# Loading the expert columns of layer 0's gathered blocks for TensorE: one load per block, or one per 13 blocks

## The chip, the cores and the metric

One core of a Trainium2 chip runs the whole program. The metric is the device time of one execution in microseconds (us), lower is better. TensorE (PE) does the matmuls, with its weight loads shown apart (PEld); DVE is VectorE, ACT is ScalarE, POOL is GpSimd, SP is SyncE. PEldq, ACTq, SPq and POOLq are the sequencers of these engines: the part that reads the instruction stream, works on registers, waits on semaphores and hands matmuls and weight loads to the engine behind it.

## What is computed

A two-layer decoder block over 4 sequences of 1024 tokens of width 256. Each layer has a gated cross attention and a gated mixture of experts. The change sits in the experts of layer 0, of which this is the reference (shortened):

```python
logits = x @ router_weight.T                       # 8 experts
top_v, top_i = jax.lax.top_k(softmax(logits), 2)   # 2 of 8 for each token
gu = jnp.einsum('th,eih->eti', x, gate_up_proj)
gate, up = jnp.split(gu, 2, axis=-1)
per_expert = jnp.einsum('eti,ehi->eth', silu(gate) * up, down_proj)
out = jnp.einsum('eth,te->th', per_expert, cw) + sigmoid(x @ w.T) * shared
```

## The kernel before, in words

The expert part of layer 0 is not computed densely. Every token's two rows are scattered into a DRAM table sorted by expert, and the table is read back in blocks of 256 rows that belong to one expert each. How many blocks an expert has depends on the data, so the kernel always runs BLOCKS = 39 of them, and VectorE writes a small table on the chip, `owner_table` (`owntab` in the source, L1290), with one number for each block: the column at which the block's expert begins in the resident weights `wgu_hi`, `wgu_lo`, `wd_hi` and `wd_lo`. A second table, `row_table` (L1298), tells SyncE where each block's rows are.

Every float32 product is made of three matmuls on split operands (`product3`, L1397 to L1399: high by high, high by low, low by high).

TensorE's program for the blocks is software-pipelined by hand. Round s of the loop does, in this order:

- `block_rows(s + 2)`: waits for the DMA that brings the block's rows, and for an earlier block's split rows (`ln_xT`), then 4 transposes (L1504).
- `block_gate_up(s)`: reads the block's column from `owner_table` into a register (L1509), waits (L1510 to L1512), then 12 matmuls against the expert's gate and up weights.
- `block_hidden(s - 1)`: 2 transposes (L1525).
- `block_down(s - 2)`: waits for `lo_ready`, the low half of that block's hidden values, which VectorE writes (L1370), then 6 matmuls against the down weights. It uses the register that round s - 2 loaded.

ScalarE evicts the transposed rows (L1107), makes silu (L1113), the high half of the hidden values (L1120) and half of the output (L1124). VectorE makes the low halves (L1357, L1370), the product (L1363) and the other half of the output (L1375). GpSimd scatters the output rows back with indirect DMAs (L997). SyncE issues the block reads (L908), ring of 12 buffers. A barrier of all engines (L840) closes the stage; layer 1 starts behind it.

The load of L1509 is one call for one value. It comes with a range check, so in the trace each block has three sequencer instructions at L1509: TENSOR_LOAD, FUSED_REGOPS and SEQ_ASSERT. Semaphore waits that stand alone are EVENT_SEMAPHORE instructions of the sequencer; a wait of the helper `want` has line L53.

Of the kernel before, what the change touches and what calls it, by code (L numbers as in the profile page):

```python
# [16 lines left out]
B, L, D = 4, 1024, 256  # L17
# [10 lines left out]
E0, UNITS = 8, 12  # L28
# [3 lines left out]
BLOCKS = T * K0 // (2 * P) + E0 - 1  # L32
# [16 lines left out]
def want(eng, sem, value):  # L49

    if isinstance(value, int) and value <= 0:
        return
    eng.wait_ge(sem, value)  # L53
# [45 lines left out]
def build(nc, io):  # L99
    root = ExitStack()  # L100
    with root:
# [3 lines left out]
        def sb(name, shape, dt=F32, at=root, side="left"):  # L105
            return at.enter_context(nc.sbuf_tensor(name, shape, dt, side=side))
# [582 lines left out]
        with two:  # L689
# [58 lines left out]
            owntab = sb("owner_table", [1, BLOCKS], I32, at=two)  # L748
# [39 lines left out]
            scat_end = [SCAT[g] + 32 * sum(s // 2 % 6 == g for s in range(BLOCKS)) for g in range(6)]  # L788

            FIRST_SCORES = BLOCKS - 10  # L790
            DENSE_PARTS = 2 * (CHUNKS - 1)

            def block_part(s, phase):

                q = DENSE_PARTS + s // 4
                return q if s % 4 == phase and q < PIECES else None
# [4 lines left out]
            def x_rows(s):  # L801
                return rows0[:, 2 * (s % NX):2 * (s % NX) + 2, :]
# [4 lines left out]
            def of_block(buf, s):  # L807
                at = s // 2 % 2 * 2 * P
                return buf[:, s % 2, :, at:at + 2 * P]
# [30 lines left out]
            with nc.Block() as block:  # L840
                @block.sync
                def _(sp):
                    def load_part(q):

                        if q < 2:
                            sp.wait_ge(w_lo_ready, 2)
                            sp.wait_ge(wd_lo_ready, 1)
                        else:
                            sp.wait_ge(part_out[q % 2], POUT + 32 * dmas(q - 2))
                        for src, dst in parts(q, wqk_d, vwo_d, staged(q, True)):  # L850
                            sp.dma_start(dst, src).then_inc(part_in[q % 2], 16)
# [10 lines left out]
                    def clear(c):  # L862
                        sp.dma_start(slots_v[:, c, :, :], bass.AP(zrow[:].tensor, 0, [[ROW, P], [0, RS], [1, ROW]]))\
                          .then_inc(cleared, 16)
                        sp.dma_start(acc_v[:, c, :, :], bass.AP(zrow[:].tensor, 0, [[ROW, P], [0, RA], [1, D]]))\
                          .then_inc(cleared, 16)
# [12 lines left out]
                    for c in range(CHUNKS):  # L879
# [3 lines left out]
                        if c < CHUNKS - 1:  # L883
                            clear(c)
                        if 2 * c < DENSE_PARTS:
                            load_part(2 * c)
# [13 lines left out]
                    for s in range(BLOCKS + 4):  # L900
# [9 lines left out]
                        if s == BLOCKS // 2 + 2:  # L910
                            clear(CHUNKS - 1)
                        if s == FIRST_SCORES:
                            sp.wait_ge(down_mm, U0)
# [479 lines left out]
                def _(pe):  # L1393
                    def product3(to, a_hi, a_lo, b_hi, b_lo, start, stop):


                        pe.matmul(to, a_hi, b_hi, start=start, stop=False)  # L1397
                        pe.matmul(to, a_hi, b_lo, start=False, stop=False)  # L1398
                        return pe.matmul(to, a_lo, b_hi, start=False, stop=stop)  # L1399
# [96 lines left out]

                    owners = {}

                    def block_rows(s):
                        pe.wait_ge(in_x[s % NX], XIN[s % NX] + 16 * (s // NX + 1))  # L1500
                        want(pe, ln_xT, XT + s - 1 if s > 1 else 0)
                        for b in range(2):
                            for k in range(KD):
                                last = pe.transpose(bank[:, s % 2, (k * 2 + b) * P:(k * 2 + b + 1) * P],  # L1504
                                                    x_rows(s)[:, b, k * P:(k + 1) * P], ident[:])
                        last.then_inc(ln_T, 1)

                    def block_gate_up(s):
                        owners[s] = pe.value_load(owntab[0:1, s:s + 1], min_val=0, max_val=(E0 - 1) * D)  # L1509
                        pe.wait_ge(ln_xT, XT + s + 1)  # L1510
                        pe.wait_ge(sg_ready, U0 + s - 1)
                        pe.wait_ge(prod_ready, U0 + s - 1)  # L1512
                        parts = [[w[:, k, bass.ds(owners[s], 2 * P)] for w in (wgu_hi, wgu_lo)] for k in range(KD)]
                        for b in range(2):
                            tok = slice(b * P, (b + 1) * P)
                            for k in range(KD):
                                last = product3(bank[:, 4 + s % 2, b * 2 * P:(b + 1) * 2 * P], of_block(x_hi, s)[:, k, tok],
                                                of_block(x_lo, s)[:, k, tok], *parts[k], k == 0, k == KD - 1)
                        last.then_inc(gate_mm, 1)

                    def block_hidden(s):
                        pe.wait_ge(prod_ready, U0 + s + 1)
                        pe.wait_ge(lo_ready, U0 + s - 1)
                        for b in range(2):
                            last = pe.transpose(bank[:, 6 + s % 2, b * P:(b + 1) * P], prod0[:, s % 2, b * P:(b + 1) * P], ident[:])  # L1525
                        last.then_inc(hT_mm, 1)

                    def block_down(s):
                        pe.wait_ge(lo_ready, U0 + s + 1)
                        want(pe, y_act, YA + s - 1 if s > 1 else 0)  # L1530
                        want(pe, y_dve, YD + s - 1 if s > 1 else 0)
                        hi, lo = (w[:, bass.ds(owners[s], D)] for w in (wd_hi, wd_lo))
                        for b in range(2):
                            tok = slice(b * P, (b + 1) * P)
                            last = product3(bank[:, 2 + s % 2, b * D:(b + 1) * D], act_hi[:, s % 2, tok], act_lo[:, s % 2, tok],
                                            hi, lo, True, True)
                        last.then_inc(down_mm, 1)

                    pe.wait_ge(table_ready, TABLE + 2)
                    pe.wait_ge(w_lo_ready, 2 + E0)  # L1540
                    block_rows(0)
                    block_rows(1)
                    for s in range(BLOCKS + 2):
                        if s == 2:
                            pe.wait_ge(chunk_added, CHUNKS)
                        if s + 2 < BLOCKS:
                            block_rows(s + 2)
                        if s < BLOCKS:
                            block_gate_up(s)
                        if 1 <= s <= BLOCKS:  # L1550
                            block_hidden(s - 1)
                        if s >= 2:
                            block_down(s - 2)
# [831 lines left out]
```

## Time and profile before

| what | value |
|---|---|
| median of 3 runs | 1028.01 us |
| lowest and highest run | 1018.74 and 1030.43 us |
| span of the profiled execution | 1055.6 us (no other time is listed for that execution) |
| PE busy in the span | 895.3 us (85%) |
| granted TensorE clock, mean | 0.924 of full speed |
| gathered blocks of layer 0 | about 365 to 516 us of the span |

The profile shows one execution, taken by the hardware profiler. Its span is 27.6 us above the median of the runs. Times in the rows are microseconds from the start of the span. In the windows view PEclk is the granted clock as a share of full speed: 1.00 is 2.4 GHz and 0.50 is 1.2 GHz. The end of a matmul is modelled, so the start of one matmul to the start of the next says more than its duration. Idle time stands in brackets behind an instruction, with what ended it; "issue" means that the profile shows nothing that the engine waited for.

### The profile page before, as it was taken

What the parts mean: (1) busy time and instruction counts of PE and PEld (TensorE: products, weight loads), DVE (VectorE), ACT (ScalarE), POOL (GpSimd) and SP (SyncE); (2) the same over time, 40 slices, a digit from 0 to 9 for tenths busy, and PEclk for the clock granted to TensorE, in tenths of its full rate; (3) what the DMA queues carried; (4) which work ended last, traced back from release to release, by engine and by line L of the source; (5) the groups of instructions that cost most, each with busy time, mean ns of one, the idle gap of its engine ahead of it and who ended that gap; (6) DMA issues with size and microseconds to landing.
All of it is one profiled execution on the core that took longest, in us unless ns stands there. A gap on an engine that the chain in (4) does not pass through costs nothing. (4 is left out here: it accounts for less than half of the span.)

```text
span 1055.6 us, 18563 instructions
## 1 busy us (share of the span) xinstructions
PE 895.3 (85%) x5465; PEld 753.2 (71%) x5465; DVE 648.2 (61%) x2128; ACT 495.7 (47%) x1781; POOL 551.9 (52%) x634
## 2 busy tenths in 40 slices
PE   4998768999998598888459899999999978999940
PEld 3563447888887488787358799999999966888720
DVE  4603034787787555464258889999999963444441
ACT  1313663444442244454257667877887741222200
POOL 1400122576677135455546866666666653877861
PEclk8978988999999798899779999999999979999985
DMA  9621875589889667986298944514426204899688
GB/s 307 201 94 51 247 209 142 129 250 253 267 237 272 209 209 220 252 300 216 96 227 206 247 122 170 177 65 152 117 66 197 85 14 115 156 222 246 80 201 162
DMA packets 157812, 189.70 MB, mean 180 GB/s; under 512 B 16035, under 2 KB 137017, under 8 KB 157714
## 3 DMA queue, kind: packets, MB, share of 16 engines
q1 hardware_dynamic: 109810, 121.87, 39.9%
q0 software_dynamic: 30720, 46.46, 20.5%
q10 hardware_dynamic: 17184, 20.19, 5.7%
q8 instruction: 46, 0.75, 0.3%
q14 instruction: 52, 0.43, 0.1%
HBM read 96.19 MB, written 103.63 MB: 189 GB/s over the span
## 5 line engine op out<-in xcount | busy, mean ns | idle before, releaser
L1875 POOL DMA_INDIRECT slots_d<-rows,place x128 | 133.4, 1042 | 65.7 <-DVE place L2095 34.5
L1934 ACT ACTIVATE att<-bank,mx 128x77 f32<-128x77 f32 x512 | 160.9, 360 | 1.2 <-DVE mx L2011 1.1
L997 POOL DMA_INDIRECT y_d<-rows x78 | 77.6, 995 | 96.3 <-DVE rows L1375 71.5
L1934 ACT ACTIVATION_READ_ACCUMULATOR att<-bank,mx 128x1 f32 x512 | 123.6, 241 | 0.0
L957 POOL DMA_INDIRECT slots_d<-rows,place x64 | 63.9, 998 | 19.0 <-issue 18.8
L1397 PE MATMUL bank<-wd_hi,act_hi 128*128 128x256 f32 (+1 forms) x206 | 68.5, 332 | 2.7 <-DVE act_lo L1370 1.4
L1889 POOL DMA_INDIRECT acc_d<-expert_out,target_rows x32 | 49.6, 1551 | 26.2 <-issue 25.4
L1399 PE MATMUL bank<-wd_hi,act_lo 128*128 128x256 f32 (+1 forms) x206 | 60.1, 292 | 0.0
L1398 PE MATMUL bank<-wd_lo,act_hi 128*128 128x256 f32 (+1 forms) x206 | 60.0, 291 | 0.0
L2011 DVE TENSOR_REDUCE mx<-bank 128x6 f32<-128x462 f32 (+1 forms) x96 | 55.3, 576 | 5.6 <-PE bank L2195 5.2
L1889 POOL DMA_INDIRECT result<-expert_out,target_rows x32 | 49.5, 1547 | 16.9 <-DMA result<-expert_out,target_rows 8.1
L951 POOL TENSOR_TENSOR act_lo<-prod,act_hi 128x512 fp32r<-128x512 f32 x28 | 36.7, 1312 | 38.3 <-ACT act_hi L1033 38.0
L2026 DVE TENSOR_TENSOR attT_lo<-bank,attT_hi 128x512 fp32r<-128x512 f32 (+2 forms) x128 | 55.8, 478 | 0.9 <-ACT attT_hi L1924 0.4
L1397 PE MATMUL bank<-x_hi,first_scores 128*128 128x512 f32 x128 | 52.9, 414 | 0.0
L1909 ACT ACTIVATE xa<-x_res,shift_a,rstd_a 128x255 f32<-128x255 f32 x32 | 19.4, 608 | 71.3 <-POOL shift_a L1842 71.3
L2038 DVE TENSOR_TENSOR att<-att,den 128x924 f32<-128x924 f32 x64 | 51.2, 800 | 2.4
L2232 PE MATMUL bank<-ident,att 128*128 128x128 f32 x320 | 50.9, 273 | 1.9 <-DVE att L2038 0.9
L1398 PE MATMUL bank<-x_lo,first_scores 128*128 128x512 f32 x128 | 51.9, 405 | 0.0
L1399 PE MATMUL bank<-x_hi,first_scores 128*128 128x512 f32 x128 | 51.7, 404 | 0.0
L1397 PE MATMUL bank<-wgu_hi,x_hi 128*128 x156 | 49.2, 316 | 2.5 <-issue 2.0
L1397 PEld LDWEIGHTS bank<-wd_hi,act_hi 128*128 128x128 f32 x206 | 41.4, 201 | 9.8 <-issue 7.7
L1921 ACT ACTIVATE attT_hi<-bank 128x512 fp32r<-128x512 f32 x64 | 39.0, 610 | 17.6 <-PE bank L2232 17.6
(322 smaller groups left out, 2998.2 us busy)
## 6 DMA issues: line engine op xcount, KB each, us to landing
rows<-slots_d SPq DMA_DIRECT2D x39, 260.0 KB
slots_d<-zrow SPq DMA_DIRECT2D x8, 1168.0 KB
expert_rows<-slots_d SPq DMA_DIRECT2D x32, 292.0 KB
expert_gate_up<-in_wgu SPq DMA_DIRECT2D x28, 256.0 KB
x_res<-y_d POOLq DMA_DIRECT2D x14, 512.0 KB
wqk_d<-wqk SPq DMA_DIRECT2D x32, 154.0 KB
vwo_d<-vwo SPq DMA_DIRECT2D x16, 308.0 KB
x_res<-in_x SPq DMA_DIRECT2D x8, 512.0 KB
```

The source lines that it names most:

```text
L957: pool.indirect_dma_start(slots0_d, bass.IndirectOffsetOnAxis(ap=place0[:, c % 3, i:i + 1], axis=0), rows_of(c)[:, i, :], None, bounds_che ...
L997: pool.indirect_dma_start(y0_d, bass.IndirectOffsetOnAxis(ap=x_rows(s)[:, b, D:D + 1].bitcast(I32), axis=0), y_rows(s, b), None, bounds_ch ...
L1397: pe.matmul(to, a_hi, b_hi, start=start, stop=False)
L1398: pe.matmul(to, a_hi, b_lo, start=False, stop=False)
L1399: return pe.matmul(to, a_lo, b_hi, start=False, stop=stop)
L1875: pool.indirect_dma_start(slots_d, bass.IndirectOffsetOnAxis(ap=place[:, n % 3, k:k + 1], axis=0), rows[:, n % 3, :], None, bounds_check=S ...
L1889: pool.indirect_dma_start(total, bass.IndirectOffsetOnAxis(ap=target[:, e % NY, b:b + 1], axis=0), y[:, e % NY, b, :], None, bounds_check= ...
L1934: last = act.activation(att[:, par, h * S:(h + 1) * S], bank[:, a, i * S:(i + 1) * S], ACT.Exp, scale=-1.0, bias=mx[:, par, h:h + 1], accu ...
L2011: dve.tensor_reduce(mx[:, par, h:h + count], e, AX.X, ALU.min).then_inc(mx_ready, 1)
L2026: last = dve.tensor_tensor(attT_lo[0:p1, cols], bank[0:p1, 3 + g % 2, at:at + w * P], attT_hi[0:p1, cols].bitcast(F32), ALU.subtract)
L2038: return dve.tensor_tensor(heads, heads, over, ALU.mult)
L2232: last = pe.transpose(bank[0:w, 3 + g % 2, (j % 4) * P:(j % 4 + 1) * P], att[:, par, j * P:j * P + w], ident[:])
```

## The change

`block_gate_up` no longer loads its block's column. A new function `load_owners(s)` reads the columns of up to 13 blocks from `owner_table` with one call for several values, each with the same range as before. It is called three times: ahead of `block_rows(0)`, behind the waits for the table and the weights, and at the head of rounds 13 and 26, ahead of `block_rows(s + 2)`. The waits, the matmuls and their order, and the other engines' programs stay.

```diff
+            OWNERS = 13
...
+                    def load_owners(s):
+                        group = range(s, min(s + OWNERS, BLOCKS))
+                        _, values = nc.values_load_multi_w_load_instructions(
+                            owntab[0:1, group.start:group.stop], engines=[mybir.EngineType.PE], min_val=0, max_val=(E0 - 1) * D)
+                        owners.update(zip(group, values))
+
                     def block_gate_up(s):
-                        owners[s] = pe.value_load(owntab[0:1, s:s + 1], min_val=0, max_val=(E0 - 1) * D)
                         pe.wait_ge(ln_xT, XT + s + 1)
...
                     pe.wait_ge(table_ready, TABLE + 2)
                     pe.wait_ge(w_lo_ready, 2 + E0)
+                    load_owners(0)
                     block_rows(0)
                     block_rows(1)
                     for s in range(BLOCKS + 2):
                         if s == 2:
                             pe.wait_ge(chunk_added, CHUNKS)
+                        if s and s % OWNERS == 0:
+                            load_owners(s)
                         if s + 2 < BLOCKS:
                             block_rows(s + 2)
```

## Rows read from the trace of the kernel before

**Rows 1.** Windows: length, PE, PEld, DVE, ACT, POOL busy (instructions), clock, DMA, GB/s.

```profile
366.30:507.00 140.70, 121.00 (x900) 114.03 (x901) 75.70 (x156) 65.94 (x156) 68.24 (x69) 0.92 0.80 242
...
460.90:464.30 3.40, 3.40 (x19) 3.40 (x18) 2.04 (x5) 1.17 (x4) 2.62 (x3) 0.50 1.03 395
464.40:467.80 3.40, 3.40 (x32) 3.40 (x31) 1.56 (x4) 2.45 (x7) 1.88 (x3) 1.00 1.02 389
...
499.70:503.10 3.40, 3.40 (x28) 3.22 (x29) 3.40 (x7) 2.18 (x7) 1.63 (x2) 1.00 0.20 68
```

**Rows 2.** Waits of PE between 369 and 507 us: total, times, longest.

```profile
PE bank L1525 <- DVE prod L1363: 10.4, 6, 3.6
PE bank L1397 <- issue: 2.0, 4, 0.7
```

**Rows 3.** Timeline of POOL at the stage's end.

```profile
527.97 0.10 POOL L1846 MEMSET xa<- 128x2 f32 x1 [5.45 <-POOLq L840]
```

**Rows 4.** Line L1509, all blocks: ns min/median/max, first and last start.

```profile
L1509 PEldq TENSOR_LOAD <-owner_table x39: 297/362/1300, 369.1 to 505.2; - x39
L1509 PEldq FUSED_REGOPS  x39: 151/151/165, 369.6 to 505.8; - x39
L1509 PEldq SEQ_ASSERT  x39: 18/18/28, 369.9 to 506.0; - x39
```

**Rows 5.** Lines L1397 (ALU_OP), L53, L1509 and L1512, 411.4 to 412.7 us.

```profile
L1397 PEldq ALU_OP  x1: 32/32/32, 411.5 to 411.5; - x1
...
L53 PEldq EVENT_SEMAPHORE  x1: 51/51/51, 411.8 to 411.8; - x1
...
L1509 PEldq TENSOR_LOAD <-owner_table x1: 302/302/302, 411.9 to 411.9; - x1
L1509 PEldq FUSED_REGOPS  x1: 151/151/151, 412.3 to 412.3; - x1
L1509 PEldq SEQ_ASSERT  x1: 18/18/18, 412.5 to 412.5; - x1
...
L1512 PEldq EVENT_SEMAPHORE  x1: 51/51/51, 412.6 to 412.6; - x1
```

**Rows 6.** Timeline of PE, 411.4 to 412.6 us (round 12's end).

```profile
411.62 0.36 PE L1397 MATMUL bank<-wd_hi,act_hi 128*128 x1 [0.35 <-DVE act_lo L1370]
...
412.41 0.38 PE L1504 MATMUL bank<-ident,rows 128*128 128x128 f32 x2
```

**Rows 7.** Line L1509 at 462.0 to 463.6, then the timeline of PE to 465.1 us.

```profile
L1509 PEldq TENSOR_LOAD <-owner_table x1: 449/449/449, 462.8 to 462.8; - x1
...
462.10 0.41 PE L1397 MATMUL bank<-wgu_hi,x_hi 128*128 x1
...
465.08 0.27 PE L1504 MATMUL bank<-ident,rows 128*128 128x128 f32 x1
```

**Rows 8.** Line L1509 at 473.0 to 475.1, and three gate matmuls in the timeline of PE.

```profile
L1509 PEldq TENSOR_LOAD <-owner_table x1: 1300/1300/1300, 473.2 to 473.2; - x1
...
475.00 0.38 PE L1397 MATMUL bank<-wgu_hi,x_hi 128*128 x1 [0.72 <-issue]
...
416.46 0.38 PE L1397 MATMUL bank<-wgu_hi,x_hi 128*128 x1 [0.37 <-issue]
...
492.99 0.38 PE L1397 MATMUL bank<-wgu_hi,x_hi 128*128 x1 [0.26 <-issue]
```

**Rows 9.** Timelines of DVE and PE ahead of the first block.

```profile
358.39 0.42 DVE L1252 TENSOR_TENSOR wd_lo<-expert_down,wd_hi 128x256 fp32r<-128x256 f32 x1
...
365.02 0.79 PE L1504 MATMUL bank<-ident,rows 128*128 128x128 f32 x4 [2.49 <-DMA rows<-slots_d]
...
369.06 1.11 PE L1504 MATMUL bank<-ident,rows 128*128 128x128 f32 x4 [1.60 <-DMA rows<-slots_d]
```

**Rows 10.** Timeline of PE: idle times before two hidden transposes.

```profile
459.57 0.44 PE L1525 MATMUL bank<-ident,prod 128*128 128x128 f32 x2 [2.77 <-DVE prod L1363]
...
499.66 0.44 PE L1525 MATMUL bank<-ident,prod 128*128 128x128 f32 x2 [2.02 <-DVE prod L1363]
```

## The prediction, made before the changed kernel ran

> **What bounds the kernel now.** I began with the page's clock and busy digits and with its list of costliest groups, and then looked only at the stretch that the change touches. The windows view gives it: from 366.3 to 507.0 us PE is busy 121.0 of 140.7 us, far more than DVE (75.7), POOL (68.2) or ACT (65.9), at a granted clock of 0.92 [rows 1]. So PE carries this stage. The stage is closed by a barrier: layer 1's first instruction on POOL starts at 527.97, released by that barrier's line, L840 [rows 3]. What PE loses in the middle of the stage therefore reaches the end, unless something else was late anyway; nothing of layer 1 can start earlier to make up for it.
>
> Next the waits of PE in that stretch. The largest is the hidden transposes' wait for VectorE's product, 10.4 us in 6 times; the waits of the gate and down matmuls that the profile puts down to nothing ("issue") are 2.0 us in 4 times [rows 2]. Only the second kind can come from the register loads.
>
> Then line L1509 by itself. Each of the 39 loads takes 297 to 1300 ns, median 362, followed by a register operation of 151 ns and an assertion of 18 ns [rows 4]. These are the sequencer's, not the array's. In one block they start at 411.9, 412.3 and 412.5 us and the next instruction follows at 412.6 [rows 5]: about 0.4 us for the load with its turnaround, and 0.3 us for one value's check. While this went on PE never stopped: it had a down matmul at 411.62 and transposes from 412.41 on, already handed over [rows 6]. So the load usually costs nothing, because the sequencer is ahead of the array.
>
> **The change part by part.** *Removed: 39 single loads.* What each costs is what the array waits behind it. The worst load (1300 ns at 473.2) has an idle gap of 0.72 us before the gate matmul at 475.00; two others have gaps of 0.37 and 0.26 us [rows 8]. I looked at the first gate matmul behind each of the 39 loads and found no further gap that no other engine explains. The sum is 0.72 + 0.37 + 0.26 = 1.35 us, taken as a gain of 1.4 us. Bounds: nothing below; above, all of the 2.0 us of "issue" before gate and down matmuls [rows 2], and more in a rival below. The cover of the other 36 loads is the work already handed over, and with the loads gone nothing else is late in their place: the next thing the sequencer meets is the same semaphore waits.
>
> *Added: three bursts.* One call for 13 values still has 13 range checks, and now they stand in a row. I take one load (0.4 us) and 13 checks of 0.3 us: 0.4 + 3.9 = 4.3 us of sequencer time in one piece. A load for 13 words does not stand in this trace. From below, the burst is 0.4 us if the checks went away or were merged; from above it is 13 times load and check, 13 x 0.7 = 9.1 us. I take 4.3, since the check is the same call's and each value has one today.
>
> *The first burst* stands behind the wait for the weights and ahead of the first block's rows. The last weights are split at 358.39 + 0.42 = 358.8 us, and the rows of the first block arrive by DMA just before 365.02 [rows 9]. The burst ends at 358.8 + 4.3 = 363.1, before the rows are there: it costs nothing. Even at 9.1 us (367.9) most of it lies ahead of the third block's rows, which come at 369.06 [rows 9]; that would cost some 1.5 us.
>
> *The second and third bursts* stand at the head of rounds 13 and 26, ahead of that round's transposes. Queued behind each on the sequencer are the 4 transposes, 12 gate matmuls, 2 hidden transposes and 6 down matmuls of the round; ACT and DVE wait for these, then POOL. How far the sequencer is ahead there decides. It cannot be far, because the down matmuls of the round before wait for `lo_ready` in the sequencer: their register operation starts at 411.5 us and the first of them runs at 411.62 [rows 5, 6]. For round 13 the burst could start at 411.8, when the wait of L53 is met now [rows 5], and the array has work until the transposes at 412.41 [rows 6]: 0.6 us of cover. The burst ends at 411.8 + 4.3 = 416.1; with 0.2 us for the next wait and weight load the transposes start at 416.3 instead of 412.4, a gap of 3.9 us. For round 26 the burst could start at about 462.1, ahead of the load now at 462.8, and the down matmuls end where the transposes start, at 465.08 [rows 7]: 3.0 us of cover, in a stretch at the low clock. The gap is 462.1 + 4.3 + 0.2 - 465.1 = 1.5 us. Together 5.4 us. Bounds: with 3.0 us of cover at both, 2 x 1.5 = 3.0; with 0.6 at both, 7.8.
>
> *The clock.* After the gap of 2.77 us at 459.57 the granted clock is 0.50 from 460.9 to 464.3, and PE starts 19 matmuls there against 32 in the 3.4 us that follow at 1.00 [rows 10, 1]: that is 1.2 GHz in place of 2.4 GHz, and (32 - 19) / 32 x 3.4 = 1.4 us lost. After the gap of 2.02 us at 499.66 the clock stayed at 1.00 to 503.1, so not each gap has this price [rows 10, 1]. I take it for both bursts, 2.8 us; bounds 0 and 2.8 here.
>
> *Sum.* 5.4 + 2.8 - 1.4 = +6.8 us against the profiled execution's own time, its span of 1055.6 us, so 1062.4. The span is 27.6 us above the median of the runs, and I carry the difference over unchanged: 1028.0 + 6.8, about 1035 us, 0.7% slower. A measurement of this kernel can tell about 1% from no change, or 10.3 us, so this is "no change" on the slow side. Own range: 3.0 + 0 - 2.0 = +1 to 7.8 + 2.8 - 0 = +10.6, that is 1029 to 1039.
>
> *A rule that speaks for a smaller cost.* The rows above show the sequencer 0.6 and 3.0 us ahead at the two places. The Trainium skill (TensorE: Matmul & The Clock Gate, the table ahead of "What a matmul computes") gives TensorE an engine queue of 64 instructions. As an estimate from that page, 32 pairs of weight load and matmul at 0.12 us each would be 3.8 us, which would leave 0.7 us uncovered of each burst and a sum near zero, some 1028 us. The rows do not show the queue filled that far at these places.
>
> **The rivals.** *A: the bursts are covered.* If TensorE has several microseconds of work handed over when a burst begins, or if the 13 checks are merged to about one, only the gain is left: 1028.0 - 1.4 = 1026.6 us, not slower than before. For it: in round 26 the cover was 3.0 us, and no more loads hold the sequencer back in between. Against: the `lo_ready` wait stops the sequencer in every round [rows 5]. It decides where the burst is under about 1 us, or the lead over 4. (The queue depth cited above is the page's rule for this case.) Chance 0.23.
>
> *B: the load is not one but thirteen* (the change doesn't do what it says). Then each burst is 9.1 us: gaps of 411.8 + 9.1 + 0.2 - 412.4 = 8.7 and 462.1 + 9.1 + 0.2 - 465.1 = 6.3 us, the clock 2.8, the first burst 1.5, less 1.4: +17.9, so 1046 us. It is slower by over 1% from bursts of about 6 us on. For it: no row shows a load of more than one word, and the check has one register operation for each value. Against: the call names one slice of the table. Chance 0.14.
>
> *C: the loads do more harm than their gaps show.* If the sequencer's lost 0.7 us or more a block also sets off some of the other stalls, then the 2.0 us of "issue" and, say, a half of the 10.4 us of waits for the product [rows 2] go as well, and the bursts hide as in A: 1028.0 - 2.0 - 5.2 = 1020.8 us. Against: the product waits for ACT, and ACT's own gaps there have no link to L1509. Chance 0.10.
>
> **How the numbers follow.** The forecast has 0.53, A 0.23, B 0.14, C 0.10. Slower by over 1% (above 1038.3): most of B and about a fifth of the forecast's cases, 0.25. Faster by over 1% (below 1017.7): a part of C, 0.06. Within 1%: 0.69. The runs of the same kernel spread from 1018.7 to 1030.4, which is in these shares. The range takes in C's 1021 and ends just short of B, 1021 to 1044.
>
> **What would show it.** In the changed profile: 3 TENSOR_LOADs at one line of `load_owners`, each followed by 13 pairs of FUSED_REGOPS and SEQ_ASSERT over some 4 us; a PE gap of 2 to 4 us before the row transposes of rounds 13 and 26, put down to "issue" or to the sequencer; a clock of 0.50 behind at least one; and no more gaps like the one at 475.00. The forecast is wrong if those two gaps are missing, if there are 13 loads in a burst, or if PE's end of the stage moves by something other than the two gaps and their clock.

## The result and the profile after

The changed kernel takes 1036.6 us (median of 4 runs, 1034.7 to 1043.5) against 1026.4 us for the kernel before in the same comparison (4 runs): a ratio of 1.0134, 95% interval 1.009 to 1.0178. Run again beside more runs of the kernel before, it had 1.0111 (1.0075 to 1.0147). It is slower by a little over 1%; the prediction had 1035 us and the same direction.

The profiled execution of the changed kernel has a span of 1032.9 us, close to its runs. The one from which I predicted had 1055.6 us where its runs had a median of 1028, so it was an unusual execution. A second profile of the kernel before (run `before_again` below) has 1018.9 us. Comparisons of waits are therefore made with that second one.

First the line that replaces L1509, over the whole stage and then load by load (what answers to [rows 4]):

```profile
L1502 PEldq FUSED_REGOPS  x39: 146/146/165, 357.6 to 456.4; - x39
L1502 PEldq SEQ_ASSERT  x39: 18/18/24, 357.8 to 456.6; - x39
L1502 PEldq TENSOR_LOAD <-owner_table x3: 2973/6087/8798, 354.6 to 444.1; - x3
...
L1502 PEldq TENSOR_LOAD <-owner_table x1: 2973/2973/2973, 354.6 to 354.6; - x1
...
L1502 PEldq TENSOR_LOAD <-owner_table x1: 6087/6087/6087, 397.9 to 397.9; - x1
...
L1502 PEldq TENSOR_LOAD <-owner_table x1: 8798/8798/8798, 444.1 to 444.1; - x1
```

There are three loads, as the change says, and 39 checks. (A word is one int32 value of the table.) But a load of 13 words takes 3.0, 6.1 and 8.8 us, where a load of one word took 0.36 us in the median. The next lines are the timeline of PE around the three loads (what answers to [rows 6, 7 and 9]):

```profile
361.34 1.11 PE L1511 MATMUL bank<-ident,rows 128*128 128x128 f32 x4 [5.24 <-issue]
...
399.47 0.28 PE L1400 MATMUL bank<-wd_hi,act_lo 128*128 x1
407.90 1.09 PE L1511 MATMUL bank<-ident,rows 128*128 128x128 f32 x4 [8.16 <-issue]
...
446.03 0.28 PE L1400 MATMUL bank<-wd_hi,act_lo 128*128 x1
456.78 1.09 PE L1511 MATMUL bank<-ident,rows 128*128 128x128 f32 x4 [10.47 <-issue]
```

The reader sees the last down matmul, then nothing until the burst is over, then the row transposes of rounds 13 and 26. These two gaps are 8.2 and 10.5 us long. Now all waits of PE in the stage, in the changed kernel (355 to 505 us; answers to [rows 2]):

```profile
PE bank L1511 <- issue: 23.9, 3, 10.5
PE bank L1398 <- DVE act_lo L1371: 0.7, 1, 0.7
PE bank L1531 <- DVE prod L1364: 0.4, 1, 0.4
PE bank L1511 <- DMA rows<-slots_d: 0.3, 1, 0.3
```

and in the second profile of the kernel before (355 to 490 us):

```profile
PE bank L1504 <- DMA rows<-slots_d: 8.9, 3, 4.1
PE bank L1525 <- DVE prod L1363: 1.1, 1, 1.1
PE bank L1397 <- DVE act_lo L1370: 0.7, 1, 0.7
PE bank L1397 <- issue: 0.6, 2, 0.5
```

The waits named "issue" rise from 0.6 to 23.9 us; 5.2 us of them stand at the stage's start, ahead of the first transposes at 361.34, and the rest is the two gaps. The waits for block rows fall from 8.9 to 0.3 us. Of the 8.9 us, 5.1 stand at the stage's start, where PE now waits behind the first burst instead; one wait of 3.8 us stands in the rounds, and in the changed kernel it is gone:

```profile
360.13 1.09 PE L1504 MATMUL bank<-ident,rows 128*128 128x128 f32 x4 [4.08 <-DMA rows<-slots_d]
...
424.55 1.11 PE L1504 MATMUL bank<-ident,rows 128*128 128x128 f32 x4 [3.84 <-DMA rows<-slots_d]
```

All the listed waits together rise from 11.3 to 25.3 us, by 14.0 us. The busy time of PE over the stage hardly moves, as the two windows show (changed kernel first, then the second profile of the kernel before; columns as in [rows 1]):

```profile
355.00:505.00 150.00, 117.02 (x946) 114.58 (x944) 83.15 (x171) 73.10 (x166) 79.21 (x78) 0.89 0.80 247
```

```profile
355.00:490.00 135.00, 116.42 (x945) 113.19 (x944) 83.21 (x171) 72.81 (x166) 78.10 (x78) 0.93 0.87 274
```

That adds 117.02 - 116.42 = 0.6 us, so +14.6 us. The instruction behind the barrier (answers to [rows 3]) starts later by 510.56 - 495.39 = 15.2 us, and the table was ready at 346.4 us in both. So all but 0.6 us of the stage's loss is accounted for in these two executions. It is more than the 10.2 us between the medians of the runs; a second profile of the changed kernel (`after_again`, at the end of the experiments) lies closer to them. First the changed kernel, then the second profile of the kernel before:

```profile
510.56 0.10 POOL L1855 MEMSET xa<- 128x2 f32 x1 [5.45 <-POOLq L841]
```

```profile
495.39 0.10 POOL L1846 MEMSET xa<- 128x2 f32 x1 [5.45 <-POOLq L840]
```

### The profile page after: what moved, and what is told of

It is laid out like the page before. It is cut to its first block and busy times, and to the rows that moved or that the text cites. A ratio compares the mean times of both kernels' runs of the same rounds, so it can differ in the third digit from the quotient of the medians.

```text
span 1032.9 us, 18527 instructions
## 1 busy us (share of the span) xinstructions
PE 882.4 (85%) x5465; PEld 747.3 (72%) x5465; DVE 648.7 (63%) x2128; ACT 496.7 (48%) x1781; POOL 553.2 (54%) x634
## 5 line engine op out<-in xcount | busy, mean ns | idle before, releaser
L1943 ACT ACTIVATION_READ_ACCUMULATOR att<-bank,mx 128x1 f32 x512 | 120.8, 236 | 0.0
L1398 PE MATMUL bank<-wd_hi,act_hi 128*128 128x256 f32 (+1 forms) x206 | 66.3, 322 | 1.3 <-DVE act_lo L1371 0.7
L1399 PE MATMUL bank<-wd_lo,act_hi 128*128 128x256 f32 (+1 forms) x206 | 58.3, 283 | 0.0
L1398 PE MATMUL bank<-x_hi,first_scores 128*128 128x512 f32 x128 | 53.5, 418 | 0.0
L1358 DVE TENSOR_TENSOR x_lo<-bank,x_hi 128x512 fp32r<-128x512 f32 x39 | 26.9, 689 | 41.9 <-ACT x_hi L1108 41.5
L1399 PE MATMUL bank<-x_lo,first_scores 128*128 128x512 f32 x128 | 52.2, 408 | 0.0
L403 POOL TENSOR_SCALAR wqT<-wqT 128x255 f32<-128x255 f32 x8 | 7.5, 942 | 77.9 <-DMA wo<-in_wo 77.9
L1398 PE MATMUL bank<-wgu_hi,x_hi 128*128 x156 | 48.2, 309 | 0.0
```

Source lines behind the costliest of these rows:

```text
L1943: last = act.activation(att[:, par, h * S:(h + 1) * S], bank[:, a, i * S:(i + 1) * S], ACT.Exp, scale=-1.0, bias=mx[:, par, h:h + 1], accu ...
```

## The experiments

The theory in hand was W: a load of 13 words is read a word at a time, and its gaps are the loss. Rivals were the 13 checks (K), the place of the load (P), a fixed price of any longer load (F, later H), and ScalarE's long stalls in the first profile (S).

**A second profile of the kernel before** (`before_again`, no edit).

> The kernel before, unchanged, for a second profile. Theory W (a load of 13 words is read a word at a time, 3 to 9 us, and its gaps in rounds 13 and 26 are the loss): a ratio of 1.00 within 0.5%, a span near 1027 us and a block stage (first block transposes to the first instruction behind the barrier) of 135 to 150 us, shorter by some 10 us than the 149 us of the changed kernel plus or minus; the 19 us of ScalarE's waits named 'remote' in the first profile mostly gone. Rival S (ScalarE's long stalls belong to the kernel before, and the change hides its gaps behind them): the stage is again 160 us or more, with 15 us or more of those waits.

Measured: ratio 0.9993 (0.9964 to 1.0022). The waits of PE are in the fence above; no wait of ScalarE in the stage is named "remote", and the prediction's largest item, the wait for VectorE's product, is 1.1 us in place of 10.4 [rows 2]. Rival S is out: those stalls are not part of every execution of the kernel before. The stage from the first block's transposes to the barrier was 135.3 us (360.1 to 495.4) and in the changed kernel 149.2 us.

**The changed kernel without range checks** (`nocheck13`): the burst is the load alone.

```diff
-    ..., engines=[mybir.EngineType.PE], min_val=0, max_val=(E0 - 1) * D)
+    ..., engines=[mybir.EngineType.PE], min_val=0, max_val=(E0 - 1) * D,
+    skip_runtime_bounds_check_because="...")
```

> The changed kernel without the 39 range checks (values as before). Theory W: the loads of 13 words stay at 3 to 9 us, each gap in rounds 13 and 26 falls by 13 x 0.28 = 3.6 us, so about 7 us come back: 1029 to 1031 us, still 3 to 5 us over the kernel before. Rival K (the 13 checks are the loss, the load overlaps): the gaps fall under 1 us and the time equals the kernel before, 1026 us.

Measured: 1026.4 us against 1021.7, ratio 1.0038 (1.0011 to 1.0064). The loads are 3.6, 6.9 and 6.1 us, and in rounds 13 and 26 there is still a gap:

```profile
408.46 0.87 PE L1512 MATMUL bank<-ident,rows 128*128 128x128 f32 x3 [5.26 <-issue]
...
450.53 0.88 PE L1512 MATMUL bank<-ident,rows 128*128 128x128 f32 x3 [3.99 <-issue]
```

The time is 4.7 us over the kernel before, as W said. The gaps left are those of the loads; the checks were worth the rest, so both parts of the burst are real. Rival K, that the checks are all of it, is out.

**Groups of 4** (`own4`) and **groups of 1 with the new call and the new place** (`own1`, the same edit with OWNERS = 1).

```diff
-            OWNERS = 13
+            OWNERS = 4
...
-                        if s and s % OWNERS == 0:
+                        if 0 < s < BLOCKS and s % OWNERS == 0:
```

> Groups of 4 in place of 13: ten loads, nine of them in the rounds. Theory W (cost by the word): a load takes 0.3 + 3 x 0.23 = 1.0 us in quiet and up to 2.7 us beside DMA; with 4 checks of 0.28 us the burst is 2.1 to 3.8 us, of which 0.5 to 3 us are covered: gaps of 0.5 to 2 us in most of the nine rounds, 5 to 14 us in all, 1031 to 1040 us. Rival F (a load has a cost of its own, whatever its words): loads of 4 words take 3 to 9 us as well, nine gaps of 3 us or more, 1050 us or more.

> Groups of 1 with the new call: the load is back to one word per block, but stands ahead of the round's transposes, where the changed kernel has it. Theory W: loads of 0.3 to 1.3 us as in the kernel before, and 0.28 us of check, nearly covered by the 0.5 to 3 us handed over: 1025 to 1031 us, a few gaps under 1 us. Rival P (the place ahead of the transposes is the loss, not the size): as slow as the changed kernel, 1036 us or more.

Measured: 0.9992 (0.9967 to 1.0018) and 0.9995 (0.9968 to 1.0021), both the same as the kernel before. So the place ahead of the transposes is not the loss (rival P is out). And W failed on its own number: the ten loads of 4 words took hardly more than one word,

```profile
L1502 PEldq TENSOR_LOAD <-owner_table x10: 328/355/922, 356.0 to 472.2; - x10
```

a median of 355 ns, not 1.0 us and more; F, with 3 to 9 us for each, failed with it. In the same nine rounds (4, 8 and so on to 36) the one-word loads of `own1` had a median of 322 ns and the four-word loads of `own4` 348 ns. Cost by the word could not be the whole rule. The next theory, U, was that up to four words in one aligned group of four are one read, and that any longer or misaligned load goes word by word.

**A ladder of load sizes.** The first attempt (`ladder`) put loads of 1 to 13 words, without checks and with unused values, into the kernel before.

> The kernel before plus loads of 1, 2, 3 ... 13 words from the head of the table, without checks and unused: once ahead of the first block's transposes, once at round 20 beside DMA; at round 30 loads of 4 and once of 8 words that begin at word 3. Theory U (up to four words in one aligned group of four are one read, a longer or misaligned load is read word by word): 0.3 us for 1 to 4 words, then about 0.23 us a word, 1.2 us for 5 and 3.0 us for 13 in the first place, two to three times that at round 20; the loads that begin at word 3 take 0.9 us or more. Rival H (a slow path with a fixed price beyond some count): all loads beyond the count take 3 us in the first place, whatever their words. Rival G (one read of 0.3 us per group of four): 0.3, 0.6, 0.9 and 1.2 us for 4, 8, 12 and 13 words.

Measured: nothing of the question. Its trace has the 39 loads of the kernel before and no others, so the unused loads had been left out of the program; its one time, 1026.1 us, lies within the spread of the kernel before. The second attempt (`ladder_kept`) kept the range checks, which use the values:

```diff
+                    def ladder(sizes, at=0):
+                        for n in sizes:
+                            nc.values_load_multi_w_load_instructions(
+                                owntab[0:1, at:at + n], engines=[mybir.EngineType.PE], min_val=0, max_val=(E0 - 1) * D)
...
                     pe.wait_ge(w_lo_ready, 2 + E0)
+                    ladder(range(1, 14))
                     block_rows(0)
...
+                        if s == 20:
+                            ladder(range(1, 14))
+                        if s == 30:
+                            ladder([2, 4, 8, 13], 3)
+                        if s == 37:
+                            ladder([13, 13])
```

> The kernel before plus loads whose values are range-checked and otherwise unused: 1, 2, 3 ... 13 words from the head of the table ahead of the first block's transposes and again at the head of round 20; 2, 4, 8 and 13 words that begin at word 3 in round 30; twice 13 words in round 37. Theory U (up to four words in one aligned group of four are one read of 0.3 us or more, a longer or misaligned load is read word by word): 1 to 4 words 0.3 to 0.9 us; from 5 words on a step to 1.2 us and then 0.23 us or more for each further word; from word 3, even 2 words take over 0.45 us. Rival H (a fixed price beyond some count): 3 us or more for all loads beyond the count. Rival G (one read per group of four): 13 words in 1.2 us where 4 take 0.3. The time of the whole is longer by some 80 us and decides nothing.

Measured, one load a line, in the first place with 4, 5, 8, 9, 12 and 13 words from word 0 (the first three loads there, of 1 to 3 words, were much longer than the same loads elsewhere, and are taken up below); then in round 20 with 3, 4 and 10 words from word 0; then in round 30 with 2, 4, 8 and 13 words from word 3; then in round 37 twice 13 words from word 0:

```profile
L1501 PEldq TENSOR_LOAD <-owner_table x1: 346/346/346, 361.4 to 361.4; - x1
...
L1501 PEldq TENSOR_LOAD <-owner_table x1: 606/606/606, 362.9 to 362.9; - x1
...
L1501 PEldq TENSOR_LOAD <-owner_table x1: 600/600/600, 370.7 to 370.7; - x1
...
L1501 PEldq TENSOR_LOAD <-owner_table x1: 854/854/854, 373.7 to 373.7; - x1
...
L1501 PEldq TENSOR_LOAD <-owner_table x1: 852/852/852, 385.8 to 385.8; - x1
...
L1501 PEldq TENSOR_LOAD <-owner_table x1: 1107/1107/1107, 390.2 to 390.2; - x1
...
L1501 PEldq TENSOR_LOAD <-owner_table x1: 836/836/836, 455.8 to 455.8; - x1
...
L1501 PEldq TENSOR_LOAD <-owner_table x1: 436/436/436, 457.6 to 457.6; - x1
...
L1501 PEldq TENSOR_LOAD <-owner_table x1: 1078/1078/1078, 474.3 to 474.3; - x1
...
L1501 PEldq TENSOR_LOAD <-owner_table x1: 538/538/538, 521.0 to 521.0; - x1
...
L1501 PEldq TENSOR_LOAD <-owner_table x1: 1196/1196/1196, 522.2 to 522.2; - x1
...
L1501 PEldq TENSOR_LOAD <-owner_table x1: 2227/2227/2227, 524.6 to 524.6; - x1
...
L1501 PEldq TENSOR_LOAD <-owner_table x1: 3104/3104/3104, 529.3 to 529.3; - x1
...
L1501 PEldq TENSOR_LOAD <-owner_table x1: 2530/2530/2530, 555.6 to 555.6; - x1
...
L1501 PEldq TENSOR_LOAD <-owner_table x1: 1113/1113/1113, 562.0 to 562.0; - x1
```

From word 0, a whole group of four words costs 0.25 us (346, 600, 852 ns for 4, 8, 12), and a word left over costs the same 0.25 us by itself (606 for 5, 854 for 9, 1107 for 13). Round 20 repeats it: its loads of 6 to 13 words are within 8 ns of those of the first place, and 3 words took longer than 4 (836 and 436 ns); only its load of 5 words was far off, 1480 ns. From word 3, all words are read one by one: 13 words take 3104 ns, 0.24 us each, though whole groups lie among them. So U was right for misaligned loads and rival G for aligned ones; H, a fixed price, is out.

The last two lines are the same load, 13 words from word 0: 2.5 us and 1.1 us. The windows of the two (columns as in [rows 1]) differ in what ran beside them:

```profile
555.50:558.20 2.70, 1.97 (x17) 1.76 (x16) 1.13 (x3) 1.51 (x4) 2.09 (x3) 1.00 0.95 305
561.90:563.20 1.30, 0.00 (x0) 0.00 (x0) 0.00 (x0) 0.00 (x0) 0.69 (x1) 0.50 0.32 113
```

But the DMA share alone does not make a load slow. In two other windows of this run no other engine was busy; the first holds the load of 3 words in the first place, which took 2489 ns, the second the load of 10 words in round 20, which took 1078 ns, as in the first place at a share of 0.05 (1079 ns):

```profile
358.00:360.50 2.50, 0.00 (x0) 0.00 (x0) 0.00 (x0) 0.00 (x0) 0.00 (x0) 0.54 1.01 310
...
474.30:475.38 1.08, 0.00 (x0) 0.00 (x0) 0.00 (x0) 0.00 (x0) 0.00 (x0) 0.50 1.05 433
```

In the changed kernel the second and third loads begin at words 13 and 26, both off the border of four, and run at DMA shares of 1.00 and 1.03:

```profile
397.90:404.00 6.10, 1.84 (x16) 1.64 (x15) 1.99 (x5) 1.73 (x4) 4.50 (x5) 1.00 1.00 325
444.10:452.90 8.80, 2.21 (x19) 2.00 (x18) 2.39 (x5) 2.07 (x5) 5.59 (x6) 0.75 1.03 411
```

Thirteen reads in 6.1 and 8.8 us are 0.47 and 0.68 us each, two to three times the 0.24 us of the ladder. What slows a single read is open: neither the DMA share nor the work of the other engines explains it by itself. The ladder tried word 3 as the only start off the border; that words 13 and 26 behave as word 3 does is taken over from it.

**Groups of 3** (`own3`) and **groups of 8** (`own8`), edits as for `own4`.

> Groups of 3 from words 0, 3, 6 and so on: of each four groups, those from word 3 and 6 (of 12) lie across a border of four words, those from 0 and 9 do not. Theory U: the loads at rounds 9, 12, 21, 24, 33 and 36 take 0.32 to 0.9 us, those at 3, 6, 15, 18, 27 and 30 take 0.69 us and up to 2 us beside DMA; gaps under 1 us, ratio 1.000 to 1.004. Rival C (the count alone decides): no difference between the two kinds.

> Groups of 8: five loads, at rounds 8, 16, 24, 32 and the start, each of two whole groups of four words. Theory U: 8 x 0.23 = 1.8 us in quiet and up to 5.4 us beside DMA, with 2.3 us of checks, gaps of 2 to 6 us in four rounds, ratio 1.006 to 1.015. Rival G (a read per group of four): 0.6 us and 2.3 us of checks, gaps under 2 us, ratio under 1.004.

Measured: ratio 1.0040 (1.001 to 1.0069) and 1.0018 (0.9988 to 1.0047). Groups of 8, two whole groups of four, took 0.6 to 1.7 us; the fastest is rival G's 0.6 us. Groups of 3, whose longest gap was 2.7 us and not under 1 us, were no faster from word 0 than from word 3: the fastest took 0.78 us from either kind of place, three reads of 0.25 us. Three words are less than a group, so each is read by itself wherever it lies, which U had wrong. What stood out instead were the loads of rounds 9, 21 and 33; here those of rounds 6, 9 and 21:

```profile
L1502 PEldq TENSOR_LOAD <-owner_table x1: 951/951/951, 376.6 to 376.6; - x1
...
L1502 PEldq TENSOR_LOAD <-owner_table x1: 2491/2491/2491, 385.4 to 385.4; - x1
...
L1502 PEldq TENSOR_LOAD <-owner_table x1: 3607/3607/3607, 427.8 to 427.8; - x1
```

These rounds leave 1 when divided by four, as round 13 does, and once in four rounds SyncE loads a piece of other weights (`load_part` by `block_part(s - 4, 1)`). That the piece's transfer is what slows them was not tried. Their loads also begin one word behind a border of four; but single words are slow in such rounds too. In `own1` they took 0.65 us in the mean in the rounds that leave 1 and 0.70 in those that leave 2, against 0.37 us in those that divide by four. So the loads of `own4` stand where a load is short, and those of the changed kernel, in rounds 13 and 26, where it is long.

One comparison leaves the rounds out. Ahead of the first transposes the first load of every run was slow: 1 word took 0.79 us (`own1`), 4 words 0.82 (`own4`), 8 words 1.71 (`own8`), 3 words 2.26 (`own3`) and 13 words from word 0 took 2.97 (the changed kernel) to 3.57 us (`nocheck13`). Counted as the ladder counts, these are 1, 1, 2, 3 and 4 reads, at 0.74 to 0.89 us each.

**Groups of 12 in pieces of 4** (`pieces12`): the burst that was forecast, with loads that are cheap.

```diff
-            OWNERS = 13
+            OWNERS = 12
...
-                        group = range(s, min(s + OWNERS, BLOCKS))
-                        _, values = ...
+                        for at in range(s, min(s + OWNERS, BLOCKS), 4):
+                            group = range(at, min(at + 4, BLOCKS))
+                            _, values = ...
```

> Groups of 12, each read by three loads of 4 words, checks as before: ten loads in four bursts, three of them at the heads of rounds 12, 24 and 36. Theory U: the loads take 0.33 to 0.9 us, the burst is 3 x 0.4 + 12 x 0.28 = 4.6 us, about the burst that was forecast; gaps of 2 to 4 us in the three rounds, 6 to 12 us in all with the clock, 1024 to 1031 us where the kernel before has 1021.7. Rival N (gaps are taken back later in the stage, since groups of 4 cost nothing): 1022 us in spite of the gaps.

Measured: 1025.8 us against 1021.3, ratio 1.0039 (1.0011 to 1.0066). The gaps before the transposes of rounds 12 and 24 are of the size forecast for the change:

```profile
400.59 0.30 PE L1512 MATMUL bank<-ident,rows 128*128 128x128 f32 x1 [3.24 <-issue]
...
443.09 0.45 PE L1512 MATMUL bank<-ident,rows 128*128 128x128 f32 x1 [4.33 <-issue]
```

Together 7.6 us, and the time rises by 4.5. Some of the gap is again taken back: the wait for rows in the middle of the rounds, 3.8 us in the second profile of the kernel before, is 1.4 us here. Rival N, that all of it is taken back, is out, since the interval lies above 1.

**The burst ahead of the down matmuls' wait** (`burst_early`).

```diff
-                        if s and s % OWNERS == 0:
-                            load_owners(s)
...
                             block_hidden(s - 1)
+                        if s + 1 < BLOCKS and (s + 1) % OWNERS == 0:
+                            load_owners(s + 1)
                         if s >= 2:
                             block_down(s - 2)
```

> The changed kernel with its second and third burst ahead of the down matmuls' wait for the low half, at the end of rounds 12 and 25, in place of the head of rounds 13 and 26. Theory U: the same loads of 13 words, 3 to 9 us and 3.7 us of checks; up to 2 us more of the burst is covered by the gate matmuls, but the 6 down matmuls now stand behind it, 0.7 us less: the gaps stay at 5 to 10 us, ratio 1.007 to 1.013. Rival Q (the sequencer's lead ahead of that wait is large and decides): gaps under 3 us, ratio under 1.004.

Measured: 1.0146 (1.0109 to 1.0182), a little above the 1.013 expected at most, which its interval includes, with gaps of 9.45 and 10.79 us ahead of the down matmuls. The place gives no cover worth the name for a burst of 11 us; rival Q is out.

**All columns at the start, without checks** (`all_at_start`), meant as a version to beat the kernel before: `pieces12` with OWNERS = 40 and the checks left out.

> All 39 columns by ten loads of up to 4 words ahead of the first block's transposes, without range checks; no load in the rounds. Theory U: ten loads of 0.33 to 0.9 us end while the first rows are still on their way, so nothing is lost there and the gaps behind single loads (0.7 us in the second profile of the kernel before) are gone: a ratio of 0.998 to 1.000 to the kernel before. If the register loads cost the kernel before more than its gaps show: below 0.995.

Measured: 1.0034 (1.0011 to 1.0056), slower, not faster. The ten loads took 0.33 to 1.47 us each there, 8 us in all, and the first transposes waited longer (6.8 us, to 363.84) than for the rows in the kernel before (4.1 us, to 360.13). A wait for rows of 10.0 us later in the stage was longer than the kernel before's 3.8 us; why is open. No version here is faster than the kernel before.

**The changed kernel again** (`after_again`, no edit).

> The changed kernel once more, beside the runs of the kernel before that the others share: ratio 1.009 to 1.018, loads of 13 words at 2.9 to 3.6 us in the first place and 6 to 9 us in rounds 13 and 26.

Measured: 1.0111, in the range; the loads took 3.2, 7.3 and 3.9 us. The third is shorter than expected, so the same load at the same place varies by over a factor of two (3.9 and 8.8 us), at nearly the same DMA share:

```profile
449.20:453.10 3.90, 2.13 (x19) 1.93 (x17) 2.31 (x5) 1.99 (x5) 2.99 (x4) 1.00 1.02 385
```

The two gaps are 9.4 and 5.6 us here. From the table's being ready (349.9 us) to the barrier's release (510.15) the stage takes 160.3 us, against 149.0 us in the second profile of the kernel before: +11.3 us, close to the +10.2 and +9.8 us of the medians.

## Why the prediction was right, and what in it was wrong

- **Direction and size.** +6.8 us was forecast; the medians differ by +10.2 us, at the upper end of the forecast's own range (+1 to +10.6), and the two intervals are 0.8% to 1.8%. So the slowdown is a little over the 1% within which it was expected to stay. The mechanism is the one forecast: the sequencer runs out of lead behind a burst, and PE stands before the row transposes of rounds 13 and 26. That the number came near is in part luck, as the next points show.
- **"One load (0.4 us) and 13 checks of 0.3 us."** The checks were right: in round 13 the 13 of them begin between 404.1 and 407.5 us, 0.28 us apart. The load term is the step that failed. It was priced like a load of one word, and it measured 6.1 and 8.8 us, and 7.3 and 3.9 us in `after_again`. By the ladder's rule the words from 13 and from 26 are read one by one, and each read was longer than the ladder's; why it was is open. `nocheck13` shows the share that is left without checks.
- **The gaps**, forecast 3.9 and 1.5 us, were 8.2 and 10.5. The cover was about right in sum: the bursts began at 397.9 and 444.1 us and the last down matmuls at 399.47 and 446.03, so 1.7 and 2.0 us with the last matmul's step, against 0.6 and 3.0.
- **Why the time then rose by less than 19 us.** The prediction said that what PE loses in the middle reaches the end, unless something else was late anyway. Something was: the wait of 3.8 us for block rows at 424.55 is gone. In the profile that I read, PE waited in the rounds for VectorE's product instead [rows 2], so this credit was not in the sum. It is gone in all four profiles with a gap of over 5 us ahead of it (both of the changed kernel, `nocheck13` and `burst_early`), 1.4 us in `pieces12` behind a gap of 3.2 us, and 4.8 to 10.0 us in `own1`, `own4`, `own8` and `all_at_start`, where no gap ahead of it in the rounds is over 1.7 us. That the row reads catch up while PE stands is the reading that fits; it was not tried by itself. The gaps were 13.2 us over the forecast in the first profile, and 9.6 us in `after_again`; this credit and the smaller terms below took back only a part.
- **The clock term** of 2.8 us was right for the two gaps: behind them the granted clock is 0.56 and 0.50, with 19 and 16 matmuls in 3.4 us. By the prediction's own working (32 at 1.00) that is 1.4 + 1.7 = 3.1 us. But PE's busy time rose by only 0.6 us, for the wait of 3.8 us that went away had such a stretch behind it too, with 15 matmuls. First the changed kernel, then the second profile of the kernel before:

```profile
407.90:411.30 3.40, 3.40 (x19) 3.40 (x19) 0.69 (x1) 0.60 (x1) 0.00 (x0) 0.56 0.99 337
456.80:460.20 3.40, 3.40 (x16) 3.40 (x17) 0.69 (x1) 0.60 (x1) 0.00 (x0) 0.50 1.00 321
```

```profile
424.60:428.00 3.40, 3.38 (x15) 2.98 (x16) 0.69 (x1) 0.60 (x1) 0.25 (x1) 0.50 1.05 398
```

- **The first burst "costs nothing".** Nearly: the first transposes started at 361.34 behind the burst, against 360.13 behind the rows in the kernel before.
- **The removed loads**, forecast at 1.4 us, are worth at most the 0.6 us of "issue" in the second profile. `own4`, with 10 loads in place of 39, puts it within 0.4% of nothing. The upper bound of 2.0 us was read too low in its own profile: it is the "issue" of L1397 alone, and L1398 and L1399, lines of the same gate and down matmuls, had 1.2 us more.
- **The rivals.** A (covered) did not come: the lead was 1.7 and 2.0 us, not over 4. C (the loads do more harm) did not come either. B named the wrong form, 13 loads, but the right kind of cost: there is one instruction that reads 13 times. Its bursts of 9.1 us compare with 9.8 (397.9 to 407.7) and 12.5 us (444.1 to 456.6) measured. Its 1046 us was too high although its bursts were too short: it too lacked the credit, and the stage rose by 11.3 to 15.2 us where B's sum has 17.9.
- **The signs named.** The three loads, the 13 checks behind each and the low clock came. The gaps were not 2 to 4 us but 8.2 and 10.5, and PE's end of the stage moved by something other than the two gaps and their clock, the wait for rows; the prediction had named this as a sign that it is wrong.
- **Carrying the difference over from one profile** was a risk that the page showed: a span 27.6 us above the median. A wait of 10.4 us on which rival C rested was not there in the second profile.

## What to carry to other kernels

A register load that hides behind queued matmuls cost nothing here, and gathering many into one saved nothing; what counts is the longest time for which the sequencer hands over no work, against the lead that it has at that place. If several values are loaded at once, the list is best cut into aligned groups of four words, with the checks spread over the rounds: groups of 4 cost as little as single loads here, while 13 cost about 1%. (The groups of 4 also stood in rounds where single loads were short.) Before pricing a stall's removal or arrival, look at a second profiled execution, above all when the first one's span is far from the median.

## What was not expected of the hardware

- One TENSOR_LOAD on TensorE's sequencer: 346 ns for 4 aligned words, 600 for 8, 852 for 12, 1107 for 13, but 3104 ns for 13 words that begin off a border of four.
- The same load of 13 words from word 0 took 1.1 us at a DMA share of 0.32 and 2.5 us at 0.95; the one at word 26 of the changed kernel took 3.9 us at 1.02 and 8.8 us at 1.03. The share is not what decides: 10 words took 1078 ns at 1.05 and 1079 ns at 0.05.
- Two gaps of 18.6 us in all, on the engine that bounds the stage, lengthened it by 15.2 us, because a wait of 3.8 us for DMA in the rounds, and the low clock behind it, were no longer there.
